# Gate and up products of an expert feed-forward on Trainium2, taken for both halves of the tokens at once in seven block products

**Profiler page.** One profiled execution on the slowest core, in us unless ns is written; L12 is line 12 of the kernel. 1 busy time (PEld: TensorE's weight loads), 2 busy tenths in 40 slices (PEclk: granted clock), 3 DMA queues, 4 the chain that ended last, 5 costly groups with the idle time before them and its releaser, 6 DMA issues.

```text
span 465.8 us, 6441 instructions
## 1 busy us (share of the span) xinstructions
PE 458.4 (98%) x2156; PEld 381.6 (82%) x2156; DVE 289.6 (62%) x484; ACT 138.9 (30%) x228; POOL 27.6 (6%) x39
## 2 busy tenths in 40 slices
PE   7999999999999999999999999999999999999997
PEld 5878888888888888878988888888888888888896
DVE  4995456744457547599739544776445665468872
ACT  4611124311142213456233111422112231152540
POOL 3940000000000000000014000000000000000000
PEclk9999999999999999999999999999999999999999
DMA  7940003250023300152022200242000000004002
GB/s 256 308 137 1 1 24 113 68 157 0 0 68 97 106 1 0 47 124 70 0 91 68 68 0 0 68 125 77 0 0 0 0 0 1 0 0 102 0 1 90
DMA packets 34897, 26.43 MB, mean 57 GB/s; under 512 B 11328, under 2 KB 34112, under 8 KB 34880
## 3 DMA queue, kind: packets, MB, share of 16 engines
q1 hardware_dynamic: 32032, 23.34, 17.0%
q10 hardware_dynamic: 2320, 2.11, 1.4%
q0 software_dynamic: 528, 0.79, 0.6%
HBM read 24.13 MB, written 2.10 MB: 56 GB/s over the span
## 4 chain that ended last, share of the span: by engine, by line
PE 91%; DVE 5%; DMA 1%; issue 1%; SPq 0%; DVEq 0%; ACT 0%
PE turn L641 62%; PE acc L641 28%; DVE w_lo L451 2%; DMA w_raw<-in_L_cond_shared_up_dram 1%; DVE h L471 1%; DVE h_hi L476 1%; PE acc L693 1%; DVE h_lo L478 0%; PE acc L729 0%; DVE xT_lo L458 0%; DVE f_lo L553 0%; SPq L245 0%; DVE w_t L551 0%; DVE xb L628 0%; PE acc L770 0%
## 5 line engine op out<-in xcount | busy, mean ns | idle before, releaser
L471 DVE SCALAR_TENSOR_TENSOR h<-act,gain,turn 128x512 f32<-128x512 f32 x96 | 71.6, 746 | 128.4 <-PE turn L641 119.9
L641 PE MATMUL turn<-xT_hi,w_lo 128*128 128x512 f32 x384 | 150.1, 391 | 0.2 <-DVE h L471 0.2
L641 PE MATMUL turn<-xT_lo,w_hi 128*128 128x512 f32 x384 | 149.5, 389 | 0.0
L641 PE MATMUL turn<-xT_hi,w_hi 128*128 128x512 f32 x384 | 149.4, 389 | 0.0
L357 ACT ACTIVATE act<-turn 128x512 f32<-128x512 f32 x96 | 57.3, 598 | 267.2 <-PE turn L641 265.2
L641 PEld LDWEIGHTS turn<-xT_hi,w_lo 128*128 128x128 f32 x384 | 72.2, 188 | 15.5 <-issue 0.6
L641 PEld LDWEIGHTS turn<-xT_hi,w_hi 128*128 128x128 f32 x384 | 72.2, 188 | 15.0
L641 PEld LDWEIGHTS turn<-xT_lo,w_hi 128*128 128x128 f32 x384 | 72.2, 188 | 14.8
L641 PE MATMUL acc<-h_hi,w_lo 128*128 128x512 f32 x192 | 75.3, 392 | 1.3 <-DVE h_lo L478 1.3
L641 PE MATMUL acc<-h_hi,w_hi 128*128 128x512 f32 x192 | 74.7, 389 | 0.0
L641 PE MATMUL acc<-h_lo,w_hi 128*128 128x512 f32 x192 | 74.7, 389 | 0.0
(11 more groups left out here) (104 smaller groups left out, 292.2 us busy)
## 6 DMA issues: line engine op xcount, KB each, us to landing
w_raw<-n_L_cond_skill_gate_dram SPq DMA_DIRECT2D x16, 256.0 KB, 3.0
w_raw<-in_L_cond_skill_up_dram SPq DMA_DIRECT2D x16, 256.0 KB, 3.5
w_raw<-n_L_cond_skill_down_dram SPq DMA_DIRECT2D x16, 256.0 KB, 3.6
x_raw<-in_x_dram SPq DMA_DIRECT2D x4, 512.0 KB, 5.8
w_raw<-_L_cond_shared_gate_dram SPq DMA_DIRECT2D x8, 256.0 KB, 4.1
w_raw<-in_L_cond_shared_up_dram SPq DMA_DIRECT2D x8, 256.0 KB, 5.0
w_raw<-_L_cond_shared_down_dram SPq DMA_DIRECT2D x8, 256.0 KB, 5.1
out_dram<-xb ACTq DMA_DIRECT2D x8, 256.0 KB, 2.3
```

The source lines that it names most:

```text
L471: ve.scalar_tensor_tensor(h32[:, s, :], act[:, s, :], gain[:, bass.ds(b * STEPS + j, 1)], turn[:, 2 * s + 1, :], ALU.mult, ALU.mult).then_ ...
L641: ins = pe.matmul(o, l, r, start=start and i == 0, stop=stop and i == len(passes) - 1, skip_group_check=True)
```

**Old kernel.**

| | us |
|---|---|
| median of 3 runs | 468.17 (467.64 to 468.26) |
| the profiled execution | 467.63 |
| its span, first to last instruction | 465.8 |
| TensorE busy, instructions | 458.4, 2156 matmuls |
| VectorE busy | 289.6 |
| ScalarE busy | 138.9 |

**Reference program.**

```python
g = jnp.einsum('bsh,hi->bsi', x, gate_w)          # 256 -> 1024
u = jnp.einsum('bsh,hi->bsi', x, up_w)
mlp = jnp.einsum('bsi,ih->bsh', jax.nn.gelu(g, approximate=True) * u, down_w)
moe = sum_of_two_experts(we * mlp) + mlp_shared
logits = jax.nn.gelu(moe[:, -1, :] @ Wp1 + bp1, approximate=False) @ Wp2 + bp2
sel = jnp.argmax(jax.nn.softmax(logits))
h = jax.nn.gelu(moe @ W1[sel] + b1[sel], approximate=False)
out = x + moe + 0.3 * ((h @ W2[sel] + b2[sel]) @ Wo + bo)
```

**Change tried.** Gate and up of one block and both halves form a 2 x 2 block product: weights (G0 G1; P0 P1 of up) against x (k-block by half). For 34 of the 48 blocks (`paired`) it is taken in seven products of a 128 x 128 weight block and a 128 x 512 x block in place of eight, three matmuls each (M1 to M7). Four sums of x blocks (`x_sums`) are formed and split once per batch, four sums of weight blocks (`w_sums`) once per chunk. M1 goes into PSUM bank A; ScalarE copies it into bank B as a seed, on which M2 accumulates (gate of half 0). A takes M6, is copied out (`b_kept`), takes M7; with `e_kept` (M5, copied out of bank D) it gives up of half 1, and after M4 it holds up of half 0. D takes M3 and with `b_kept` gives gate of half 1. The plain tiles stay for the first two chunks of the shared step in batch 0, the first one in batch 1, and the last two chunks of step three in both.

Besides: h_hi is rounded by ScalarE (`h_round`) instead of VectorE; two weight buffers instead of four; both batches' x have buffers of their own, to which the results are added, so that GpSimd's additions go and bo joins the bias of c (`c_bias`); SP issues the stores; the first chunks of batch 1 are split at the end of batch 0; the work at the end of the expert sum and of the second feed-forward stands in another order; GELU outputs there have four buffers; all loops are written out.

```diff
+    HEAD = (2, 1)
+    TAIL = 2
...
+    G0, G1, PR3, PU1, PS1, PN2, PR4, PD = 0, 1, 2, 3, 4, 5, 6, 7
+    XT1, XV2, XV3, XV4 = 4, 5, 6, 7
+
+    def paired(j, c, b):
+        return not (j == 0 and c < HEAD[b]) and not (j == STEPS - 1 and c >= CHUNKS - TAIL)
...
-        w_raw = sb("w_raw", [P, CHUNKS, PARTS, CW])
-        w_hi = sb("w_hi", [P, CHUNKS, PARTS, CW], fp32r)
-        x_raw = sb("x_raw", [P, TT, H])
-        xb = sb("xb", [P, TT, H])
-        xT_hi = sb("xT_hi", [P, 2, KH, HALF], fp32r)
+        w_raw = sb("w_raw", [P, SLOTS, 6, CW])
+        w_sum = sb("w_sum", [P, 4, CW])
+        w_hi = sb("w_hi", [P, SLOTS, 9, CW], fp32r)
+        xo = sb("xo", [P, B, TT, H])
+        xT_hi = sb("xT_hi", [P, 8, HALF], fp32r)
...
+        b_kept, e_kept, up1, gate1 = (f_raw[:, n * HALF:(n + 1) * HALF] for n in range(4))
+        x01 = w2_t[:, 0:HALF]
+        x_sum = {XT1: c32[:, 0, 0, :], XV2: c32[:, 0, 1, :], XV3: c32[:, 1, 0, :], XV4: c32[:, 1, 1, :]}
...
+            def h_round(b, j, i, t):
+                m = h_no[b, j, i, t]
+                sc.wait_ge(h_done, m + 1)
+                if m >= RING:
+                    sc.wait_ge(down_done, m - RING + 1)
+                sc.activation(h_hi[:, m % RING, :], h32[:, m % 2, :], ACT.Copy).then_inc(h_hi_done, 1)
+
+            def pair(b, j, i, before, between):
+
+                n = pair_no[b, j, i]
+                A = turn[:, BANK_A[n % 2], :]
+                if before:
+                    h_round(*before, 1)
+                sc.wait_ge(m_done[1], n + 1)
+                sc.activation(turn[:, BANK_B, :], A, ACT.Copy).then_inc(a_seeded, 1)
+                sc.wait_ge(m_done[5], n + 1)
+                if n:
+                    sc.wait_ge(up1_done, n)
+                sc.activation(e_kept, turn[:, BANK_D, :], ACT.Copy).then_inc(e_saved, 1)
+                if before:
+                    h_round(*before, 0)
+                sc.wait_ge(m_done[6], n + 1)
+                if n:
+                    sc.wait_ge(gate1_done, n)
+                sc.activation(b_kept, A, ACT.Copy).then_inc(b_saved, 1)
+                sc.wait_ge(m_done[2], n + 1)
+                gelu((b, j, i), 0, turn[:, BANK_B, :])
+                for C, piece in between:
+                    hi(C, piece)
+                sc.wait_ge(gate1_done, n + 1)
+                gelu((b, j, i), 1, gate1)
...
+            def w_sums(C, which):
+                n = 3 * pair_chunk_no[C]
+                r = w_raw[:, C % SLOTS]
+                if which == 0:
+                    for i in (0, 1):
+                        ve.wait_ge(w_loaded[C % SLOTS][i], 16 * (C // SLOTS + 1))
+                    ve.tensor_tensor(w_sum[:, 0:2, :], r[:, 2:3, :].broadcast_to([P, 2, CW]), r[:, 0:4:3, :],
+                                     ALU.subtract).then_inc(w_summed, 1)
+                elif which == 1:
+                    ve.wait_ge(w_summed, n + 1)
+                    ve.tensor_tensor(w_sum[:, 2, :], r[:, 0, :], w_sum[:, 1, :], ALU.subtract).then_inc(w_summed, 1)
+                else:
+                    ve.wait_ge(w_summed, n + 2)
+                    ve.tensor_tensor(w_sum[:, 3, :], r[:, 1, :], w_sum[:, 2, :], ALU.subtract).then_inc(w_summed, 1)
...
+            def x_sums(b, n):
+                if n == 0:
+                    ve.wait_ge(x01_kept, b + 1)
+                    ve.wait_ge(x_transposed, 4 * b + 4)
+                    ve.tensor_tensor(x_sum[XT1], x01, acc[:, 0, 0, :], ALU.subtract).then_inc(x_summed, 1)
+                elif n == 1:
+                    ve.wait_ge(x_summed, 4 * b + 1)
+                    ve.tensor_tensor(x_sum[XV2], x_sum[XT1], acc[:, 1, 1, :], ALU.add).then_inc(x_summed, 1)
+                elif n == 2:
+                    ve.tensor_tensor(x_sum[XV3], x01, acc[:, 1, 1, :], ALU.add).then_inc(x_summed, 1)
+                else:
+                    ve.wait_ge(x_summed, 4 * b + 2)
+                    ve.tensor_tensor(x_sum[XV4], acc[:, 0, 1, :], x_sum[XV2], ALU.subtract).then_inc(x_summed, 1)
+            def xs_lo(b, n):
+                q = (XT1, XV2, XV3, XV4)[n]
+                ve.wait_ge(xs_hi_done, 4 * b + n + 1)
+                ve.tensor_tensor(xT_lo[:, q, :], x_sum[q], xT_hi[:, q, :].bitcast(fp32),
+                                 ALU.subtract).then_inc(xs_split, 1)
...
+            def pair(b, j, i, before, slots):
+
+                n = pair_no[b, j, i]
+                if before:
+                    up0_product(*before)
+                    h_rest(*before, 1)
+                piece_work(slots[0])
+                if before:
+                    h_rest(*before, 0)
+                piece_work(slots[1])
+                ve.wait_ge(m_done[7], n + 1)
+                ve.wait_ge(e_saved, n + 1)
+                ve.tensor_tensor(up1, turn[:, BANK_A[n % 2], :], e_kept, ALU.add).then_inc(up1_done, 1)
+                ve.wait_ge(m_done[3], n + 1)
+                ve.wait_ge(b_saved, n + 1)
+                if n:
+                    ve.wait_ge(gelu_done, gelu_no[b, j, i, 0])
+                ve.tensor_tensor(gate1, turn[:, BANK_D, :], b_kept, ALU.add).then_inc(gate1_done, 1)
+                piece_work(slots[2])
+                ve.wait_ge(up1_done, n + 1)
+                h_product((b, j, i), 1, up1)
...
+                        if C in pair_chunk_no:
+                            slots = (([(C, "sum", 0)], [(C, "sum", 1), (C, "sum", 2)], [(C, "lo", "g")]),
+                                     ([(C, "lo", "rs")], [(C, "lo", "nr"), (C, "lo", "u1")], [(C, "lo", "d")]))
...
+                for n, (i, t) in enumerate(TAIL_TILES):
+                    if n == 5:
                         take_moe(b, 0)
                         router_logits(b)
                         router_choice(b)
+                    tile_product(b, j, i, t)
+                    if n == 0:
+                        lo(C, "g")
+                        lo(C, "u")
+                    if n == 2:
+                        lo(C, "d")
+                    if n == 6:
+                        split_moe(b, 0)
+                    if n == 7:
                         ve.wait_ge(f_hi_done, 2 * b + 1)
                         ve.tensor_tensor(f_lo[:, f_part[0]], f_raw[:, f_part[0]],
+                                         f_hi[:, f_part[0]].bitcast(fp32), ALU.subtract).then_inc(f_split[0], 1)
+                    h_rest(b, j, i, t)
...
+            def tile_gate(b, j, i, t):
+
+                C = chunk_no(b, j, i // 2)
+                m = h_no[b, j, i, t]
+                if m >= 2:
+                    pe.wait_ge(h_done, m - 1)
+                pe.wait_ge(split["g"], count(C, "g"))
+                product(turn[:, banks(b, j, i, t)[0], :],
+                        [w_term(C, G0 + k, i, 2 * t + k) for k in range(KH)], True, True).then_inc(gate_done, 1)
...
+            def pair(b, j, i, first, waiting):
+
+                n = pair_no[b, j, i]
+                C = chunk_no(b, j, i // 2)
+                A = turn[:, BANK_A[n % 2], :]
+                B_ = turn[:, BANK_B, :]
+                D = turn[:, BANK_D, :]
+                h1 = h_no[b, j, i, 1]
+                pe.wait_ge(split["g"], count(C, "g"))
+                pe.wait_ge(h_done, h1 - 1 if first else h1 - 2)
+                product(A, [w_term(C, G0, i, 0)], True, True).then_inc(m_done[1], 1)
+                if first:
+                    pe.wait_ge(xs_split, 4 * b + 4)
+                pe.wait_ge(split["rs"], count(C, "rs"))
+                if n:
+                    pe.wait_ge(gate1_done, n)
+                product(D, [w_term(C, PS1, i, XT1)], True, True).then_inc(m_done[5], 1)
+                down_half(waiting[0], 0)
+                pe.wait_ge(a_seeded, n + 1)
+                pe.wait_ge(split["nr"], count(C, "nr"))
+                product(A, [w_term(C, PN2, i, XV2)], False, True).then_inc(m_done[6], 1)
+                product(B_, [w_term(C, G1, i, 1)], False, True).then_inc(m_done[2], 1)
+                down_half(waiting[0], 1).then_inc(down_done, 1)
+                pe.wait_ge(b_saved, n + 1)
+                product(A, [w_term(C, PR3, i, XV3)], False, True).then_inc(m_done[7], 1)
+                pe.wait_ge(e_saved, n + 1)
+                product(D, [w_term(C, PR4, i, 3)], False, True).then_inc(m_done[3], 1)
+                down(waiting[1])
+                pe.wait_ge(up1_done, n + 1)
+                pe.wait_ge(split["u"], count(C, "u1"))
+                product(A, [w_term(C, PU1, i, XV4)], False, True).then_inc(m_done[4], 1)
...
                 t = 1 - u
                 bank = 2 * u + q % 2
+                pe.wait_ge(fold_split, 2 * b + 2)
                 pe.wait_ge(inner_split, 2 * FT * b + FT * (u + 1))
-                pe.wait_ge(inner_gelu, 2 * FT * b + FT + bank + 1)
+                pe.wait_ge(inner_gelu, 2 * FT * (b + 1))
                 for i in range(2):
...
+                    for _ in range((2, 1, 1, 1, 2, 0, 1, 3)[n]):
+                        down(waiting.pop(0))
...
```

(53 more changed lines are left out.)

808 lines of the change are left out of this document (489 added, 319 removed).

**Estimate beforehand.** TensorE, busy 98%, was taken to bound the kernel at 0.2267 us per 512-column matmul. 467.63 - 23.1 + 8.6 = 453.1 us for the profiled execution, so 453.7 as median; range 447.5 to 463, eight times in ten.

**Outcome.** Run time went down by 3.4%.

The changed kernel takes 451.67 us (median, 451.42 to 453.48) against 468.03 us for the kernel before, measured beside it: a ratio of 0.966, 95% interval 0.9633 to 0.9686. The profiled execution took 451.42 us with a span of 449.6, against 467.63 and 465.8: 16.2 us less, where the sum said 14.5.

A forecast was written before the change was run, and what follows sets the result against it.

The forecast's parts named there:

- The term of 23.1 us: TensorE in the pairs: 34 blocks times 3 matmuls removed, at 0.2267 us each, 23.1 us less.
- The pair at nothing: Steady pair: the work of VectorE and ScalarE fits into TensorE's 7.48 us, so nothing is charged.
- The seed's cover: ScalarE's seed copy ready 0.45 us before M6 needs it, the tightest cover; without it each 0.1 us costs 3.4 us.
- first pair: M5 of each batch's first pair waits for the fourth split sum of x on VectorE: 2.0 and 1.0 us.
- clearing acc: Clearing acc ahead of the pairs waits for four sums on VectorE: about 0.5 us for both batches together.
- pair to plain: Passage from pairs to plain tiles: first gate waits for the product of half 1, 0.4 us, twice.
- end of the expert sum: Last plain tiles: down 7 ends late behind VectorE's list, 1.8 us lost, twice; at most 0.8 more each if W1 is late.
- the term of the last products: Last products wait for all eight GELUs and fold_lo, behind bias_c: 1.5 us in batch 0, 0.7 in batch 1.
- In place of the 1.5 of before: Joints cost 10.1 us, less the old kernel's 1.5 us of TensorE waiting for VectorE: 8.6 us given back.
- The joints did not hide better: Rival at the joints: half of the 8.6 us back gives 449, all of it 445; chance 0.13.
- The pair did not open: Rival in the pair: five slower hand-overs miss the seed's cover by 0.2 us, 6.8 us in all, 457 to 464; chance 0.16.
- The slower one: Rival: waits met just in time stop early weight loads, 0.1 us per group in pairs, 471 to 484 us; chance 0.08.

The follow-up runs named there:

- the first experiment: M1 issued twice in each pair of the changed kernel, so a pair has 36 matmuls again; 473.65 us.
- the tail's order: Changed kernel with the first moe block split earlier and the last tile's h_lo ahead of f_lo at the end of each expert sum; 449.19 us.
- the lean pair's run: Changed kernel with M7, M3 and M4 taking one pass in place of three, 27 matmuls a pair; 424.88 us.
- two edits of order: Changed kernel with split sums of x one head tile earlier, plus earlier moe split and h_lo ahead of f_lo at the expert sum's end; 446.11 us.

**Why the prediction was right, and where it was off.**

**What bounds it.** Right: with 33 matmuls a pair takes 33 x 0.2267 and with 36 it takes 36 x 0.2267. The term of 23.1 us is what the first experiment and the step of the pairs show.

**The pair at nothing.** Right, with a timetable met within about 0.1 us. The terms behind it were near: a PSUM-to-PSUM copy takes 0.58, just under both bounds; the sum with a repeated operand (L585) 0.68, the lower end; the product with both operands in SBUF 0.75, not nearer to 0.69. The seed's cover was 0.53 where I had 0.45, and one more copy (0.52 from start to start) used it up to the hundredth. The size of a miss was understated only in one respect: it begins at a cover of zero with 0.18 us per pair at once, 32 x 0.18 = 5.8 us, not with 0.

**The joints.** All but one (the wait for nav) were foreseen, each under its own name. Measured as the gap of TensorE's starts beyond 0.2267, from the same timeline: first pair 1.86 and 0.92 (forecast 2.0 and 1.0); clearing acc 0.66 (0.5); pair to plain 0.41 twice (0.4); end of the expert sum, batch 0: nav 0.36, down 6 0.29 and down 7 0.90, 1.55 in all or about 1.9 with the refills behind them (1.8). **Over-charged** is the term of the last products: 0.94 and 0.19 in place of 1.5 and 0.7. Its clock was good on one side only. From the start of the sixth plain tile (183.83) fold_lo ends at 215.96, at 32.1 as forecast; but TensorE is there at 215.07, at 31.2 and not at 30.7. It had already lost the wait for nav, which the forecast did not have, and some refills. What TensorE had lost on the way there it did not lose again at fold_lo, as fold_lo ended where the forecast had it. That is no rule for waits in series: when the waits for h_lo went (the tail's order), fold_lo came earlier too and its wait stayed at 1.1.

**In place of the 1.5 of before.** This credit was mis-sized, and it is the largest part of the miss. The list of waits counts only the time that has a releaser. In TensorE's timeline, all steps of over 0.28 us behind a 512-column matmul, less the regular step of 0.2267, add up to 3.6 us before and to 9.5 after, to which the two waits for fold_lo add 1.1. So the joints cost 10.6 us, a little more than the forecast's 10.1, but the kernel before had lost 3.6 and not 1.5: 10.6 - 3.6 = 7.0 us are given back, not 8.6.

**The start.** 0.86 us of the result is not the change's: the first gate matmul starts at 8.91, before the change at 9.77. The start of the kernel before (timeline, TensorE), to be held against the first lines of the changed kernel:

```profile
5.82 1.94 PE L729 MATMUL acc<-ident,x_raw 128*128 128x128 f32 x8 [1.07 <-DMA x_raw<-in_x_dram]
...
9.77 0.77 PE L641 MATMUL turn<-xT_hi,w_lo 128*128 128x512 f32 x1
```

The same eight transpositions take 1.94 in one and 1.07 in the other. TensorE's clock accounts for it. In the run with the rounding on VectorE the two groups of eight differ in the same way, 1.06 and 1.97 (the second with the first gate matmul running beside its end), and the granted clock over each is on record, the third number from the right:

```profile
5.75 1.06 PE L1037 MATMUL acc<-ident,xo 128*128 128x128 f32 x8 [1.15 <-DMA xo<-in_x_dram]
7.87 1.97 PE L1037 MATMUL acc<-ident,xo 128*128 128x128 f32 x8 [1.05 <-DMA xo<-in_x_dram]
```

```profile
5.75:6.81 1.06, 1.05 (x8) 0.83 (x8) 0.39 (x1) 0.39 (x1) 0.00 (x0) 1.00 1.11 373
7.87:9.84 1.97, 1.97 (x9) 1.97 (x10) 1.57 (x3) 1.12 (x2) 1.72 (x3) 0.50 1.11 354
```

At 1.00 eight take 1.06, at 0.50 they take 1.97; the lean pair's run shows the same. In the kernel before the trace's record of the clock begins only 10.6 us after the first instruction, in the changed kernel 5.3 us, and the page's row counts what lies ahead of the record as full clock. In all eleven traces the first eight take 1.06 or 1.07 where the record has begun by then and 1.94 where it has not; that the clock was at its lower level in the latter is inferred from the lengths. With the same work on TensorE ahead of it, the first gate matmul came at 9.47 to 9.94 in seven of the experiments and at 8.89 and 8.93 in two. So this part of the difference between the two profiled executions is luck. (0.4 of it also stands in the gaps, since the slow first matmuls of before are among them.)

So -23.1 + 7.0 - 0.9 = -17.0, against 16.2 measured in the profiled executions. The other 0.8 is spread over the rest of the timeline: the regular step is 227.05 ns in place of 226.84 for some 1700 matmuls (0.4), the 240 matmuls of 256 columns take 29.0 in place of 28.7 us (0.3), the transpositions ahead of the last products, with the waits for fold_lo behind them, are 1.45 longer by the starts and not 1.1 (0.3), and the end is 0.1 shorter. Against the -14.5 of the forecast's sum that is 1.6 too much given back and 0.9 of luck, less the 0.8 that it did not have.

**The rivals.** The joints did not hide better: they cost 10.6 in all, against 10.1; only the last products came cheaper. The pair did not open. The slower one had a true mechanism and no place to act in the change. No load of w_raw released a wait of TensorE in a pair, and the clock did not fall at the joints.

**What to carry to other kernels.**

Where one engine is saturated, a matmul taken out is worth its step, provided that a written timetable of the other engines closes with a margin; here half a microsecond per 7.5 us was enough, and one 0.52 us copy more cost 6 us of the gain. What such a change gives back lies at the joints between stages, and more than half of it was only the order of the work on a second engine: two edits of order brought 5.6 us more. Credit old waits by gaps in the timeline, not by the list of releasers, and for waits in series ask whether the work waited for moves along with the first. Read the waits of the weight loads beside those of the matmuls, and compare the first matmul's start before a difference of a microsecond is put down to an edit.

**What the runs showed of the hardware beyond that.**

- A wait met in the moment it is due appears under no matmul in the list of idle time, only under the weight loads (PEld, 9.7 us, 32 times), yet costs 0.15 us at its group and 0.18 per pair: the weight load starts with the end of the wait (65.73), and its matmul's record is 0.50 long in place of 0.39.
- At the start of the span eight 128x128 transpositions can take 1.94 us in place of 1.06 while the page's row of the granted clock shows nine tenths for that slice: in six of the eleven traces the record of the clock begins only 9.0 to 10.6 us in, and the row counts what lies ahead of it as full clock. Where the record covers it, they take 1.06 us at 1.00 and 1.97 at 0.50. The first gate matmul moves by up to 1.0 us (8.89 to 9.94).
